# A vision-transformer layer: three engines take their work within an attention group in another order

### Which function is being tuned?

```python
h = tokens(x)                                   # (64, 37, 192)
c = layernorm(h) @ (w_in + 8 * (B_in @ A_in)) + b_in
q, k, v = heads(split(c, 3))                    # 12 heads of 16
w = softmax(where(causal, q @ k.T, -1e9))
h = h + (w @ v) @ (w_out + 8 * (B_out @ A_out)) + b_out
xn = layernorm(h)
scores = softmax(mean(xn, axis=1) @ Wg.T)       # (64, 3): the best expert per image
h = h + best_score * (gelu(xn @ W1[e] + b1[e]) @ W2[e] + b2[e])
```

### Which lines change?

The order of instructions changes on three engines. On ScalarE the probability copy of pair 0 comes before the exponentials of pair 2, and that of pair 1 between the two chunks of the key copies. On VectorE the add to h comes before the sums of pair 0. On GpSimd the normalisation of pair 2 and the inverse deviation of a later group come before the splitting of weights.

```diff
@@ GpSimd, group(g)
-                if 1 <= g <= W_GROUPS:
-                    split_low(g - 1)
                 if pairs_of(g) > 2:
                     normalise(g, 2)
                 if g + 2 < NG:
                     inverse_std(g + 2, 0)
+                if 1 <= g <= W_GROUPS:
+                    split_low(g - 1)
@@ ScalarE
+        K_FIRST, K_REST = (0,), (1,)
-            def copy_k(n):
+            def copy_k(n, chunks):
                 act.wait_ge(k_done, n + 1)
-                for c in range(2):
+                for c in chunks:
...
@@ ScalarE, group(g)
+                copy_prob(g, 0)
                 if pairs_of(g) > 2:
                     exps(g, 2)
-                copy_prob(g, 0)
                 if 1 <= g <= W_GROUPS:
                     split_high(g - 1)
                 if g + 1 < NG:
-                    copy_k(g + 1)
+                    copy_k(g + 1, K_FIRST)
                 copy_prob(g, 1)
                 if g + 1 < NG:
+                    copy_k(g + 1, K_REST)
                     copy_q(g + 1)
...
-            copy_k(0)
+            copy_k(0, K_FIRST + K_REST)
@@ VectorE, group(g)
                 norm(g + 1, 0)
+                if g > 0:
+                    add_attention(g - 1)
                 sums(g, 0)
                 if g > 0:
-                    add_attention(g - 1)
                     moments(g - 1, 1)
```

### What did one profiled run look like?

How to read it: one execution, slowest core, us unless ns; L and a number is a source line. 1 busy time by engine, 2 the same in 40 slices (tenths; PEclk the granted TensorE clock), 3 DMA queues, 4 the chain that set the end, 5 groups by cost and what they waited for, 6 DMA issues and landing times.

```text
span 334.3 us, 8913 instructions
## 1 busy us (share of the span) xinstructions
PE 297.0 (89%) x3145; PEld 233.2 (70%) x3146; DVE 219.2 (66%) x569; ACT 142.4 (43%) x342; POOL 99.6 (30%) x165
## 2 busy tenths in 40 slices
PE   8998998989989899999898758887999999999675
PEld 3686787878878787878787657543666666666564
DVE  0448487887969595969696947567855555554254
ACT  1132435454454555453636233135544444443331
POOL 0316418171625344453627142205000000000231
PEclk9999999999999999999999979999999999999855
DMA  6893202020201111020000000000000000000034
GB/s 208 286 421 129 82 3 84 3 84 2 82 5 39 45 12 73 2 85 1 2 2 2 2 1 2 2 0 0 3 0 3 2 0 0 0 0 0 19 86 116
DMA packets 7346, 15.76 MB, mean 47 GB/s; under 512 B 2122, under 2 KB 5132, under 8 KB 7056
## 3 DMA queue, kind: packets, MB, share of 16 engines
q1 hardware_dynamic: 6346, 15.00, 13.4%
q10 hardware_dynamic: 966, 0.28, 0.4%
HBM read 13.46 MB, written 1.82 MB: 46 GB/s over the span
## 4 chain that ended last, share of the span: by engine, by line
PE 51%; DVE 23%; issue 11%; ACT 7%; DMA 3%; POOL 2%; ACTq 1%; POOLq 1%; DVEq 0%
PE turn_ps L839 7%; PE score_ps L825 6%; PE work_ps L825 6%; PE att_ps L699 6%; PE att_ps L839 5%; PE work_ps L630 4%; ACT k_x L469 4%; DVE row_max L953 4%; DVE v_bd L943 3%; DVE row_sum L965 3%; PE score_ps L672 3%; DMA causal_sb<-in_causal 3%; PE work_ps L651 3%; DVE xn L915 2%; PE score_ps L603 2%
## 5 line engine op out<-in xcount | busy, mean ns | idle before, releaser
L367 POOL TENSOR_TENSOR prob<-prob,inv_sum 128x444 f32<-128x444 f32 x32 | 29.7, 931 | 78.5 <-DVE inv_sum L970 78.5
L474 ACT ACTIVATE prob<-prob 128x444 f32<-128x444 f32 x32 | 18.4, 574 | 75.8 <-DVE prob L958 75.8
L614 PE MATMUL work_ps<-early 128*111 128x192 f32 x264 | 47.3, 329 | 3.0 <-DVE h L896 3.0
L614 PEld LDWEIGHTS work_ps<-early 128*111 128x111 f32 x264 | 41.9, 176 | 5.2 <-DVE h L896 4.6
L699 PE MATMUL att_ps<-prob_t,v_bd 111*64 111x37 f32 x512 | 21.6, 232 | 14.2 <-ACT prob_t L482 14.1
L436 POOL TENSOR_TENSOR prob<-staged,one 128x74 f32<-128x74 f32 x21 | 6.1, 310 | 92.4 <-DVE staged L1137 81.8
L1125 DVE CAST early<-hid 128x333 f32 (+1 forms) x54 | 18.1, 335 | 23.4 <-ACT hid L567 23.2
L699 PEld LDWEIGHTS att_ps<-prob_t,v_bd 111*64 111x64 f32 x512 | 17.9, 140 | 21.2 <-ACT prob_t L482 20.4
L839 PE MATMUL turn_ps<-early,w2a_hl 128*128 128x333 f16 x162 | 31.9, 306 | 0.7 <-ACT staged L573 0.7
L1127 DVE TENSOR_TENSOR early<-hid,early 128x333 f32 (+1 forms) x54 | 27.4, 507 | 7.5 <-DVE early L1125 2.1
L651 PE MATMUL work_ps<-qkv_hl,xn_room 128*128 128x192 f16 x320 | 30.0, 246 | 0.2 <-DVE v_bd L943 0.2
(11 more groups left out here) (130 smaller groups left out, 553.8 us busy)
## 6 DMA issues: line engine op xcount, KB each, us to landing
early<-in_x SPq DMA_DIRECT2D x10, 666.0 KB, 4.1
staged<-in_w SPq DMA_DIRECT2D x1, 2304.0 KB, 9.2
staged<-in_w SPq DMA_DIRECT2D x1, 1728.0 KB, 14.0
out<-h SPq DMA_DIRECT2D x10, 144.0 KB
early<-in_x SPq DMA_DIRECT2D x2, 333.0 KB, 6.7
early<-in_tok_w SPq DMA_DIRECT2D x2, 288.0 KB, 4.2
early<-in_w_in SPq DMA_DIRECT2D x1, 576.0 KB
out<-h SPq DMA_DIRECT2D x10, 22.5 KB
```

The source lines that it names most:

```text
L367: pool.tensor_tensor(pr, pr, inv_sum[i % 2][:].unsqueeze(2).broadcast_to([128, HEADS, TOK]), ALU.mult).then_inc(prob_ready, 1)
L614: mm = pe.matmul(work_ps[2][0:TT, t * DIM:(t + 1) * DIM], x_sb[n % 2][:, k, t * TT:(t + 1) * TT], tok_w_sb[:, k, :], start=(k == 0), stop= ...
```

### What were the times without the change?

| | us |
|---|---|
| time, median of 3 runs (335.82 to 336.53) | 336.16 |
| the profiled execution's own time | 336.25 |
| its span in the profile | 334.3 |
| TensorE matmul busy (PE) | 297.0 (89%) |
| VectorE busy (DVE) | 219.2 (66%) |
| ScalarE busy (ACT) | 142.4 (43%) |
| GpSimd busy (POOL) | 99.6 (30%) |

### What was predicted before the run?

TensorE sets the pace in the attention groups. Gains of 10.4 us (eight groups), 0.7 us (first) and 2.9 us (tenth) make 14.0 us, less 1 us: 13 us, so 323.2 us, between 320.0 and 328.5 us.

### Did it help?

Change in run time: -5.3%.

The changed kernel takes 318.55 us, median of 4 runs (317.98 to 318.78), beside 336.35 us for the kernel before on the same chip: a ratio of the means of 0.9466, 95% interval 0.9442 to 0.949. That is 17.8 us, where 13 us were predicted. The profiled execution took 318.71 us, its span is 316.8 us, 17.5 us shorter than before.

The account below looks back on a forecast made before the run.

Parts of the forecast that it names:

- these three waits: TensorE in eight attention groups: 1.09 us a group for the two probability copies, 0.37 us for the add to h.
- another 1 us for waits that might reappear: Whole kernel: 1 us taken off the 14.0 us sum for waits that reappear, leaving 13 us.
- the caution: Eight groups and total: 1.3 us a group taken instead of 1.46 us, and 1 us off the sum.
- query copies that might set the scores: ScalarE in eight groups: query copies stay behind all key copies, about level with next scores; one reason for 1.3 us.
- GpSimd's move: GpSimd's pair 2, ready just before TensorE took it up, would be the next wait without the move; no gain itself.
- the tenth group: Group without an embedding: TensorE waits 3.62 us for the copy of pair 0; 2.9 us expected back at next scores.
- the first group: First attention group: only the copy of pair 1 can gain, 0.7 us.
- The way to a slower kernel: Nine groups: sums delayed by the add and ScalarE waiting for the transpose reach TensorE; about 340 us, slower chance 0.04.

### Why was the prediction right in its mechanism and short in its size?

The main cause: in each of eight groups TensorE no longer waits for the add to h and for the two probability copies, and the group takes 15.90 us where it took 17.69 us; that is 14.35 us of the 17.5 us by which the span shrank. The prediction named these three waits and gave them 1.46 us a group, of which it took 1.3 us, and from its sum it took off another 1 us for waits that might reappear. That is the step that failed, a term that was mis-sized: 1.79 us a group came back, and nothing had to be taken off. Of the 4.5 us by which the gain in the span went beyond the predicted 13 us, the price of the waits makes some 2.6 us (1.79 against 1.46 us, eight times) and the caution 2.3 us (0.16 us, eight times, and the 1 us); smaller terms take 0.4 us off.

- The prediction priced each wait at the idle time in its row (0.37, 0.32 and 0.77 us). Over seven groups the idle time of TensorE did fall by just that, 1.46 us a group, but its busy time fell as well, by 0.34 us a group, for the same 1576 matmuls at the same granted clock of 1.00. Recorded durations of neighbours overlap where TensorE runs on without a wait (transposes of 0.55 us, the next start 0.38 us behind theirs), and a wait ends that overlap. With only the add to h put back behind the sums, a wait shown as 0.37 us came back and the group grew by 0.62 us. The records of the weight loads had nearly the whole price: over the seven groups their idle time fell by 12.14 of the 12.56 us, and ahead of the embedding they waited 0.58 us in the kernel before, where the matmuls' row shows 0.37 us.

The Trainium skill, "TensorE: Matmul & The Clock Gate", in "Step-by-step: what each phase is for", says that the drain of one matmul overlaps the fill of the next, and that an isolated matmul cannot hide its drain. The Trainium skill, "Perfetto Trace Analysis", in "Tensor Engine Instruction (MATMUL, LD_WEIGHTS)", says that a matmul's end in the profile is estimated, not observed. The trace is in line with the first: an overlap of recorded durations of 0.17 us is there without the wait and gone with it. Whether that overlap is drain, and that ends are estimated, no run here shows; nor does one separate drain from weights not yet loaded.

- The prediction held back 0.16 us a group, and 1 us at the end, for query copies that might set the scores and for waits that might reappear. The query copies cost 0.05 us a group, which the 1.79 us already hold, and VectorE's wait ahead of its use of the second transpose shrank from 3.00 to 1.39 us in a group but did not end. In the eight groups no matmul waits in the place of the three; only the weight load of pair 1 still waits 0.19 us for its copy. The caution was not needed.
- The prediction called GpSimd's move necessary, no gain of its own. That was right: with that move alone undone the kernel took 326.19 us, as TensorE waited 0.83 us a group for pair 2, a wait that the kernel before did not show in these groups.
- For the tenth group, where no embedding hid the copy of pair 0, 2.9 us were predicted and 2.90 us measured. That they agree so closely is partly luck: behind its waits there TensorE ran at a granted clock of 0.64. With GpSimd's order put back, which leaves this group's order as it is, the clock there was 1.00, and the way from the transposes of the normalised tokens to the next scores took 9.41 us instead of 10.18 us. For the first group 0.7 us were predicted and 0.44 us measured, since there the scores wait 0.23 us for the query copies.
- The way to a slower kernel (sums held up by the add, ScalarE held up by a transpose) did not come about: VectorE's and ScalarE's waits have room for both. ScalarE waits 1.84 us for the transpose of pair 0, and then still 1.38 us for VectorE ahead of the exponentials of pair 2.

What the prediction did not see is that two of its three waits stand in series, the one for the add and the one for the copy of pair 0. With the add alone moved, the kernel took 335.73 us (ratio 0.9966, 0.9952 to 0.998): TensorE's wait for the add went from 3.0 us to nothing over eight groups, and that for the copies from 8.7 to 12.6 us. With the copy of pair 0 alone put back, the kernel took 328.37 us and the wait was 0.81 us, where it had been 0.32 us. So the prices of the parts do not add up: undone one at a time they cost 0.62 us (add), 0.88 us (pair 0), 0.79 us (pair 1) and 1.03 us (GpSimd) a group, 3.32 us together, while all four together brought 1.79 us. Of the difference, 1.03 us is GpSimd's part, which took away no wait of the kernel before, and some 0.5 us is the add's gain, which is lost as well when only the copy of pair 0 is put back.

### What carries over to other kernels?

Price a wait of TensorE from the start of the instruction ahead of it to the start of the one behind it, beside the same two instructions in a place without the wait; the idle time in the matmul's row was too small in all four parts undone here (0.37 us shown and 0.62 us paid for the add). Look at the weight load's row too: what it waited beyond its idle time without the wait came within 0.05 us of the price each time (0.58 us for the add), and that rule was found here after the fact. In a program of fixed orders, look at what stands ahead of an instruction in its own engine's order: the copy of pair 0 was ready to run and stood behind exponentials that were not. Move the waits of one period together, and also the engine that is ready just in time, as GpSimd was: moved alone, the add lengthened the next wait, and the group gained only 0.13 us.

### What did the runs show of the hardware that was not expected?

The same VectorE instructions in another order took less time. From the first row maximum of a group to that of pair 2 it is 8.24 us before (113.79 to 122.03 us) and 8.10 us after (106.44 to 114.54 us). It goes with the place of the add alone: with only the add moved it is 8.09 us, and with only the add put back 8.23 us. Before, the statistics of h followed directly on the add that they read, and started 0.53 us behind the add's start; after, the sums, which do not need it, started 0.47 us behind. The statistics, too, took 0.54 us to the next start behind the add, and 0.47 us behind a reciprocal that they do not read. This fits the 0.13 us a group that the add alone brought, since ScalarE's exponentials of pair 2 wait for this chain; that the dependence between neighbours is the reason was not tested by itself.

In the tenth group TensorE is slow after its waits in both kernels. Before, after 3.62 us of waiting, the granted clock (third figure from the end) went from 1.00 to 0.53:

```profile
190.70:195.00 4.30, 0.69 (x4) 0.49 (x4) 4.17 (x11) 0.88 (x2) 2.78 (x4) 1.00 0.01 2
195.00:198.60 3.60, 3.57 (x31) 3.17 (x32) 1.41 (x4) 0.49 (x2) 1.18 (x2) 0.53 0.00 0
```

and after, behind waits of 1.43 and 0.51 us, from 1.00 to 0.64:

```profile
174.70:177.80 3.10, 1.22 (x10) 0.80 (x8) 3.00 (x12) 0.97 (x2) 1.17 (x3) 1.00 0.00 0
177.80:182.60 4.80, 4.75 (x42) 3.97 (x42) 3.88 (x7) 2.69 (x6) 3.53 (x4) 0.64 0.01 2
```

A mean of 0.53 is close to the lower level of 1.2 GHz for the whole stretch, and 0.64 holds that level for most of a longer one. Removing most of the waiting did not spare the group this slow stretch; the keys took 1.86 us after and 2.03 us before, where the other groups have 1.16 us. But the lengths of the waits do not settle it. With GpSimd's order put back the same group had waits of 1.44 and 0.51 us, and from 185.50 to 190.30 us, behind them, the granted clock was 1.00 and the keys took 1.16 us. What made the difference stays open.
